# Edge attributes in 1 MB loads of four groups, with the zero fills paced to match

**Profiler page.** The page is one execution under the profiler, slowest core; times in us unless marked ns, Lnnn a source line. Parts: engine busy times, 40 slices in busy tenths (PEclk is TensorE's granted clock), DMA queues, the critical chain, the costliest instruction groups (busy, mean ns, idle before and its releaser), DMA issues. The chain is left out here.

```text
span 1304.1 us, 25654 instructions
## 1 busy us (share of the span) xinstructions
PE 1062.2 (81%) x5742; PEld 777.4 (60%) x5742; DVE 1053.8 (81%) x3543; ACT 913.9 (70%) x2104; POOL 826.3 (63%) x797
## 2 busy tenths in 40 slices
PE   4675899999999999999996478888677777777762
PEld 3444678888888888888885244555444444444441
DVE  6672588898898989898989198999878888888872
ACT  3663588989898989898988356666565665655582
POOL 2777777777777732112122754777777777777776
PEclk8776899999999999999999698998998998989975
DMA  8999576677777766565654311111121112121111
GB/s 304 334 344 377 144 228 218 214 222 222 234 223 232 221 212 195 185 194 191 187 192 156 87 46 34 45 46 47 50 54 50 53 52 57 50 55 55 54 41 35
DMA packets 116651, 193.67 MB, mean 149 GB/s; under 512 B 35708, under 2 KB 45506, under 8 KB 113508
## 3 DMA queue, kind: packets, MB, share of 16 engines
q1 hardware_dynamic: 86568, 123.38, 30.3%
q0 software_dynamic: 25088, 43.70, 11.6%
q10 hardware_dynamic: 4924, 25.92, 5.4%
HBM read 97.72 MB, written 102.72 MB: 154 GB/s over the span
## 5 line engine op out<-in xcount | busy, mean ns | idle before, releaser
L390 POOL DMA_INDIRECT rows<-table_scratch,gather_i x196 | 197.2, 1006 | 244.3 <-SPq L358 186.3
L383 POOL DMA_INDIRECT out<-an,out_idx x196 | 221.1, 1128 | 65.3 <-issue 62.2
L390 POOL DMA_INDIRECT attr_sb<-table_scratch,src_idx x196 | 209.9, 1071 | 77.7 <-issue 74.0
L383 POOL DMA_INDIRECT table_scratch<-rows,scatter_i x196 | 194.6, 993 | 75.3 <-issue 55.8
L985 PE MATMUL bank<-w_sb,hT 128*128 128x128 f32 x1568 | 201.1, 281 | 0.0
L985 PEld LDWEIGHTS bank<-w_sb,hT 128*128 128x128 f32 x1568 | 182.4, 191 | 22.2 <-issue 22.2
L534 ACT ACTIVATE o<-o,nb,rs 128x128 f32<-128x128 f32 x392 | 160.8, 487 | 0.0
L585 ACT ACTIVATE xT<-bank 128x512 f32<-128x512 f32 x49 | 29.3, 597 | 165.5 <-PE bank L1007 165.5
L549 ACT ACTIVATE hT<-bank,b_sb 128x512 f32<-128x512 f32 x196 | 122.3, 676 | 5.8 <-PE bank L974 5.8
L541 ACT ACTIVATE x<-x,nb,rs 128x128 f32<-128x128 f32 x294 | 123.1, 487 | 2.6 <-DVE nb L736 2.6
L518 ACT ACTIVATE x_hi<-bank 128x512 fp32r<-128x512 f32 x98 | 58.6, 598 | 85.1 <-PE bank L960 74.9
(11 more groups left out here) (139 smaller groups left out, 2798.2 us busy)
## 6 DMA issues: line engine op xcount, KB each, us to landing
xn<-x SPq DMA_DIRECT2D x98, 256.0 KB
an<-table_scratch SPq DMA_DIRECT2D x98, 256.0 KB
table_scratch<-x SPq DMA_DIRECT2D x98, 256.0 KB
out<-o SPq DMA_DIRECT2D x98, 256.0 KB
table_scratch<-mx ACTq DMA_DIRECT2D x24, 1024.0 KB, 7.4
attr_sb<-attrT SPq DMA_DIRECT2D x49, 256.0 KB, 4.7
reset_sb<-reset_scratch SPq DMA_DIRECT2D x49, 128.0 KB
table_scratch<-rows,scatter_i POOLq DMA_INDIRECT x196
```

The lines of the kernel that those rows point to most:

```text
L383: pool.indirect_dma_start(out=target, out_offset=bass.IndirectOffsetOnAxis(ap=index[:, j:j + 1], axis=0), in_=source(j), in_offset=None, b ...
L390: pool.indirect_dma_start(out=target(j), out_offset=None, in_=source, in_offset=bass.IndirectOffsetOnAxis(ap=index[:, j:j + 1], axis=0), b ...
```

**Starting point.**

| what | in the profile before |
|---|---|
| span of the profiled execution | 1304.1 us |
| busy: PE, DVE, ACT, POOL | 81%, 81%, 70%, 63% |
| scan of one edge group (VectorE, L661) | 1283 ns |
| scans of groups 4 to 48 | 24.46 to 101.75 us |
| loads of `attr_sb` (SyncE) | 49 of 256 KB, 4.7 us to landing |
| fills of the table (ScalarE's queue) | 24 of 1 MB, 7.4 us to landing |
| VectorE idle before the scans for a load of `attr_sb` | 17.7 us in 14 waits |
| first `an` load issued (SyncE) | 97.5 us |
| first addition of `xn` on VectorE (L725) | 128.07 us |
| SyncE waiting for that line, 90 to 160 us | 42.0 us, longest 22.1 us |

**Reference program.**

```python
agg = segment_sum(edge_attr, dst) / max(counts, 1)
h = relu(concat([x, agg]) @ W1 + b1)             # 256 hidden
x = layernorm(x + h @ W2 + b2)
q, k, v = split(x @ qkv_w.T + qkv_b)             # 8 heads of 16
w = segment_softmax((q[dst] * k[src]).sum per head / 4, dst)
x = layernorm(x + segment_sum(v[src] * w, dst) @ out_w.T + out_b)
```

**Change tried.** Attributes are laid out in chunks of four groups (`CHUNK`, 13 of them, the last of one group), loaded at 8 KB a partition into two buffers: `attr_sb`, and `an`, which the first stage did not use before. The first chunk still comes as four loads of 2 KB a partition; chunk c waits until the scans of chunk c - 2 are done. The first `an` loads of means now wait for 48 scans. The fills go out behind every third group, which leaves five behind the loop. Loops of the load and the scan are unrolled in full.

```diff
-ZPACE = 4
+ZPACE = 3
+CHUNK = 4 * GROUP
+CHUNKS = -(-EPAD // CHUNK)
...
+        attr_chunk = [attr_sb[:, :, :].rearrange("p a e -> p (a e)"), an[:, :, :, :].rearrange("p a j f -> p (a j f)")]
...
-            def attr_load(g, k):
-                wait(sp, s["a_scan"], g - 3)
-                stand(sp, "gate_sp")
-                sp.dma_start(attr_sb[:, k, :], attrT[bass.ds(g, 1), :, :].rearrange("g p e -> (g p) e"))\
-                    .then_inc(attr_in[k], 16)
+            def chunk_load(c):
+                wait(sp, s["a_scan"], 4 * (c - 1))
+                cols = min(CHUNK, EPAD - c * CHUNK)
+                sp.dma_start(attr_chunk[c % 2][:, 0:cols], attrT[c, :, 0:cols]).then_inc(chunk_in[c % 2], 16)
 
             for g in range(4):
-                attr_load(g, g)
+                sp.dma_start(attr_chunk[0][:, g * GROUP:(g + 1) * GROUP], attrT[0, :, g * GROUP:(g + 1) * GROUP])\
+                    .then_inc(attr_in[g], 16)
+            chunk_load(1)
...
-            for g in range(4, 8):
-                edge_load(g, g % 4)
...
-            for g in range(8, 24):
-                edge_load(g, g % 4)
-            steps(sp, EG, 0, edge_load, begin=24)
+            for c in range(2, CHUNKS):
+                chunk_load(c)
+                if CHUNKS - 5 <= c < CHUNKS - 1:
+                    x_load(c - CHUNKS + 5, c - CHUNKS + 5)
...
+            sp.wait_ge(s["a_scan"], 4 * (CHUNKS - 1))
             for q in range(4):
                 mean_load(q, q)
...
-            def sums(g, k, _=None):
+            def sums(g, k):
+                c = g // 4
                 dve.wait_ge(s["a_same"], g + 1)
-                dve.wait_ge(attr_in[k], slot_count(g, k, 16))
+                if c == 0:
+                    dve.wait_ge(attr_in[k], 16)
+                else:
+                    dve.wait_ge(chunk_in[c % 2], 16 * (c // 2 + c % 2))
...
-                V.tensor_tensor_scan(sumT[:, k, :], banks[MASK_BANKS[k]][:, :], attr_sb[:, k, :], start,
+                V.tensor_tensor_scan(sumT[:, k, :], banks[MASK_BANKS[k]][:, :], attr_chunk[c % 2][:, k * GROUP:(k + 1) * GROUP], start,
...
-            steps(dve, EG, 0, sums, begin=4)
+            for g in range(4, EG):
+                sums(g, g % 4)
```

More of the change, by code:

```diff
@@ L179, in build @@
         attr_in = [sem(f"attr_in{k}") for k in range(4)]
+        chunk_in = [sem(f"chunk_in{k}") for k in range(2)]
         zero_out = [sem(f"zero_out{k}") for k in range(len(ZREGIONS) - 1)]
@@ L1062 @@
     src_p = np.concatenate([src, np.zeros(pad, src.dtype)])
-    attr_p = np.concatenate([np.asarray(edge_attr_128), np.zeros((pad, P), np.float32)])
+    attr_p = np.concatenate([np.asarray(edge_attr_128), np.zeros((CHUNKS * CHUNK - EDGES, P), np.float32)])
     head = np.arange(P) // HD
     ins = {
-        "x": x, "attrT": attr_p.reshape(EG, GROUP, P).transpose(0, 2, 1),
+        "x": x, "attrT": attr_p.reshape(CHUNKS, CHUNK, P).transpose(0, 2, 1),
         "dst_tile": dst_p.reshape(ET, P).T, "next_tile": next_p.reshape(ET, P).T, "src_tile": src_p.reshape(ET, P).T,
```

**Estimate beforehand.** The prediction took the DMA engines to bound the first stage; their earlier drain and the earlier loop end plus shorter issue tail, each about 5 us, were counted once: 1303.9 - 5 = about 1299 us, range 1290 to 1307 us.

**Effect.** The kernel now needs 2.4% more time.

The changed kernel took 1337.87 us, the median of four runs (1329.48 to 1339.28), against 1304.64 us: a ratio of 1.0243, 95% interval 1.0203 to 1.0284. The ratios in this document are estimated from the single runs (here a fifth of 1334.68 us is among them), so they can differ by about 0.001 from the quotient of the two medians. The changed kernel is 33 us slower where 5 us faster was forecast. The profiled execution is the shortest of the four, 1329.48 us, so its trace shows less of the loss than the median.

A forecast was written before the change was run, and what follows sets the result against it.

The forecast's parts named there:

- The first stage is bound by the DMA engines: First stage: DMA engines, not VectorE, set the pace, busy share 0.97 at 346 GB/s and 1.01 at 382 GB/s.
- Four fills fewer behind the loop free ScalarE about 4.8 us earlier: Between loop end and node stage: removing four of nine fill issues, 10.85 us for nine, saves about 4.8 us.
- the four fills that moved into it: First-stage loop: 4.2 MB of fills moved into already full DMA engines lengthen it by up to 11 us.
- The DMA engines drain 5.1 us earlier because 8 KB packets cost less per MB: First stage: 12.85 MB of attributes at the fills' 2.69 us a MB instead of 3.09 save 5.1 us.
- From there the node stage is limited by its own engines, so the shift reaches the end: Node stage onward: its own engines limit it, so the 5 us earlier start carries through, 1303.9 to about 1299 us.
- The way to a slower time: 1 MB loads into two buffers come late, at 1309 us: First-stage loads: eleven later chunks each about 1.5 us late, giving 1309 us; chance 0.15 of slower by over 0.3%.

**Why the prediction was wrong.**

**The cause of the result is code fetching on VectorE, which the prediction did not think of.** The change wrote out a loop of scans in full, and so moved VectorE's node loop by 81 instructions in its program. At the new place the loop's code was fetched again at each turn: 55 packets of 8 KB on the queue that carries instructions instead of 13 between 200 and 700 us, and nine pauses of up to 4.3 us at the loop's first instruction, each followed by about 1.4 us at a later one. Padding of 47 idle instructions, which puts the loop back where it stood modulo 128, took the changed kernel from 1337.87 to 1292.41 us; 81 idle instructions in the unchanged kernel took it from 1305.32 us (measured beside these runs) to 1350.04 us. Padding by 128, which leaves the place modulo 128 as it is, left the changed kernel at 1336.67 us.

The Trainium skill, "Runtime: NRT & Kernel Launch", section "Instruction fetch mechanics", says that a taken branch whose target is not in the engine's window of instruction blocks must wait for a DMA fetch of the target. The pauses of up to 4.3 us at the loop's first instruction, with the extra code packets, agree. The same section of the Trainium skill gives blocks of 16 KiB, 256 instructions. Here the measurement decides: the packets are of 8 KB, and a shift of 128 instructions leaves the behaviour as it was.

Step by step:

- *The first stage is bound by the DMA engines.* This held: their share of busy time is 0.93 to 0.98 between 30 and 110 us before, and 0.92 to 1.01 after, at up to 383 GB/s.
- *Four fills fewer behind the loop free ScalarE about 4.8 us earlier.* This held, and only its size was off. ScalarE's issues behind the loop took 5.8 us less; the forecast took 10.85 us for nine issues, but its rows hold eight. The loop itself ended 1.3 us later, where the four fills that moved into it had been given up to 11 us. Together the first evacuation of the node stage started at 109.86 instead of 114.23 us, 4.4 us earlier.
- *The DMA engines drain 5.1 us earlier because 8 KB packets cost less per MB.* The size and the reason both missed. With the node loop put back at its place by 47 idle instructions, the change was worth 12.9 us (1292.41 against 1305.32 us), not 5. With the 1 MB loads kept and the fills again behind every fourth group, that kernel took 1303.95 us, 0.998 of the kernel before (0.9964 to 1.0003). So almost all of the gain hangs on the pace of the fills; whether that pace needs the large loads was not tried. The larger packets themselves saved little: the load queue took 2.95 us a MB in the changed kernel and 3.13 with the old pace, before 3.09, where 2.69 was assumed. The DMA engines did drain earlier: from 130 to 140 us their share is 0.35, before 0.89. What was missed is a stall in the node stage's first groups, in which TensorE waited 5.22 us for a load of `xn`, and 0.87 us in the changed kernel. With five fills behind the loop VectorE's wait behind it ended at 135.10 instead of 143.91 us, a gain of 8.8 us where ScalarE's own was 4.4; with nine fills again it ended at 145.10 us.
- *From there the node stage is limited by its own engines, so the shift reaches the end.* This is the step that failed. It took the stages behind the edit as untouched, and none of their lines did change. But VectorE's loop there waited for its own code, which cost 45.5 us (1337.87 against 1292.41 us) against the 12.9 us gained.
- *The way to a slower time: 1 MB loads into two buffers come late, at 1309 us.* The waits did come, 0.84 to 3.61 us ahead of nine of the chunks, 15.8 us in all. But the small loads had cost the same scans 14.6 us in 13 waits. The last scan started at 101.75 us, where it ended before, so it came about 1.3 us late. That is no part of the loss behind 140 us.

**What to carry to other kernels.**

When a change adds or removes instructions ahead of a loop that an engine runs as a loop (not written out in full), compare the idle time without a releaser ("issue" in the profile) at the loop's first instruction and the packets of the instruction queue, before looking for a cause in the data. Here a loop body of 270 instructions on VectorE cost about 5 us a turn or nothing, by where it stood in the program. An idle stretch of the same engine ahead of the loop can take the padding: 47 idle instructions were worth 45 us, and the node stage's first evacuation started at 109.97 us with them, 109.86 us without.

**What was not expected of the hardware.**

The cost turns with the place of the loop, that is, the position of its first instruction in VectorE's program. Places that are equal modulo 128 behaved alike: the node loop paused at 569 and at 697 (57 modulo 128), and not at 488 and 616 (104). Both of VectorE's later loops, over the nodes and over the edges of the second layer, have 270 instructions. The loop at places 104 and 8 (modulo 128) was not fetched again at each turn, the loop at 55 and 57 was, in all the kernels traced here.

If code is held in blocks of 128 instructions, 270 of them lie in three or in four blocks by the place of the first, and one offset of the program's start (60 to 70) would put just 55 and 57 into four. That is argued from the counts, not shown: the offset was not measured, and no other places were tried. A rule of alignment would fit these four places too, as 104 and 8 are multiples of 8, and 55 and 57 are odd.

The edge loop shows the reverse side. It was fetched again at each turn in the kernel before (26 code packets between 790 and 1240 us) and not in the changed one (12). Yet the time from the first addition of the edge stage to the end of the span hardly shows it. With the fetches it was 538.4 us before (1304.1 - 765.7), 534.9 us in the changed kernel with 47 idle instructions (1288.6 - 753.7) and 538.3 us with the old pace of fills as well (1306.4 - 768.1). Without them it was 535.3 us in the changed kernel (1327.7 - 792.4), 535.3 us in the kernel before with 81 idle instructions (1345.2 - 809.9) and 534.5 us in the changed kernel with 128 (1336.8 - 802.3). So there the same fetches cost at most about 4 us, and in one execution nothing.
